# Reordering VectorE's small checks, splitting the last expert pair, and storing once in an eight-core Mamba and mixture-of-experts block

**Trace summary.** How to read it: one execution, slowest core, us unless ns; L and a number is a source line. 1 busy time by engine, 2 the same in 40 slices (tenths; PEclk the granted TensorE clock), 3 DMA queues, 4 the chain that set the end, 5 groups by cost and what they waited for, 6 DMA issues and landing times.

```text
span 75.7 us, 1388 instructions; the slowest of 8 cores (74.6 to 75.7 us)
## 1 busy us (share of the span) xinstructions
PE 64.0 (85%) x370; PEld 51.7 (68%) x370; DVE 50.7 (67%) x132; ACT 37.5 (50%) x77; POOL 26.4 (35%) x40
## 2 busy tenths in 40 slices
PE   2999999999999999159998998999999999973000
PEld 1346968885877587057776767999999899862000
DVE  0001298881589989999920289977997799898800
ACT  0612697649977966995002459332223998300000
POOL 4200000000857910830699999700000049820000
PEclk9999999999999999995599999999999999999955
DMA  0798999999200000000000000000000000000011
GB/s 0 202 209 214 261 360 360 351 282 331 87 9 4 0 0 0 0 0 0 0 4 0 0 0 0 9 0 0 0 0 4 0 9 0 0 0 0 4 47 40
DMA packets 1963, 5.28 MB, mean 70 GB/s; under 512 B 352, under 2 KB 1120, under 8 KB 1568
## 3 DMA queue, kind: packets, MB, share of 16 engines
q1 hardware_dynamic: 1520, 4.89, 20.8%
q10 hardware_dynamic: 432, 0.26, 1.9%
HBM read 5.02 MB, written 0.13 MB: 68 GB/s over the span
## 4 chain that ended last, share of the span: by engine, by line
PE 65%; DVE 17%; issue 9%; ACT 2%; DVEq 1%; ACTq 0%
PE bank L334 65%; DVE unrouted L1248 3%; DVE v_base L1033 2%; DVE t_direct L1105 2%; DVE h_hi L1263 1%; DVE h_lo L1265 1%; DVE work L1103 1%; DVE uB L1098 1%; DVE zC L1093 1%; DVE uC L1089 1%; DVE v_base L1040 1%; DVE xs L1261 1%; ACT sq L770 1%; DVE bound L958 1%; DVE unrouted L1254 1%
## 5 line engine op out<-in xcount | busy, mean ns | idle before, releaser
L334 PE MATMUL bank<-warm 128*128 128x512 bf16 x32 | 10.6, 472 | 1.4 <-DVE warm L1051 1.4
L334 PE MATMUL bank<-w_down,work 128*128 128x128 f32 x72 | 9.7, 278 | 0.5 <-DVE work L1232 0.4
L334 PEld LDWEIGHTS bank<-w_down,work 128*128 128x128 f32 x72 | 8.8, 191 | 0.9 <-issue 0.9
L786 ACT ACTIVATE work<-bank 128x512 f32<-128x512 f32 x9 | 5.5, 611 | 7.2 <-PE bank L334 7.2
L908 POOL TENSOR_TENSOR weighed<-weighed 128x512 f32<-128x512 f32 x3 | 3.9, 1301 | 13.2 <-ACT weighed L762 13.0
L900 POOL TENSOR_TENSOR w_gate_lo<-w_gate,w_gate_hi 128x384 fp32r<-128x384 f32 x6 | 6.4, 1059 | 3.8 <-DVE scale L1121 3.8
L334 PEld LDWEIGHTS bank<-warm 128*128 128x128 bf16 x32 | 3.6, 116 | 5.6 <-issue 3.7
L1232 DVE TENSOR_TENSOR work<-work,bank 128x512 f32<-128x512 f32 x9 | 6.1, 683 | 0.6 <-ACT work L786 0.6
L900 POOL TENSOR_TENSOR w_up_lo<-w_up,w_up_hi 128x384 fp32r<-128x384 f32 x6 | 6.2, 1030 | 0.0
L883 POOL TENSOR_SCALAR A_neg<-A_pos 128x32 f32<-128x32 f32 x1 | 0.3, 292 | 16.4 <-ACT A_pos L725 16.4
L762 ACT ACTIVATE weighed<-bank,combs 128x128 f32<-128x128 f32 x16 | 4.6, 426 | 1.1 <-DVE combs L1226 1.1
(11 more groups left out here) (195 smaller groups left out, 153.6 us busy)
## 6 DMA issues: line engine op xcount, KB each, us to landing
w_gate<-w_gate_in SPq DMA_DIRECT2D x1, 1152.0 KB, 7.7
w_up<-w_up_in SPq DMA_DIRECT2D x1, 1152.0 KB, 11.0
w_down<-w_down_in SPq DMA_DIRECT2D x1, 1152.0 KB, 13.4
lates<-lates_in SPq DMA_DIRECT2D x1, 272.0 KB, 5.8
setup<-setup_in SPq DMA_DIRECT2D x1, 263.0 KB, 3.4
w_mod<-w_mod_in SPq DMA_DIRECT2D x1, 256.0 KB, 5.6
projs<-projs_in SPq DMA_DIRECT2D x1, 144.0 KB, 5.5
x_sb<-x ACTq DMA_DIRECT2D x1, 128.0 KB, 3.1
```

Source lines behind the costliest of these rows:

```text
L334: return nc.tensor.matmul(out, lhsT, rhs, start=start, stop=stop)
L786: A(sg[:, q % SG_RING], ps_g[q % 2][:], ACT.Silu).then_inc(sg_ready, 1)
```

**Starting point.**

- time, median of 3 runs: 77.9 us (77.57 to 78.22)
- the profiled execution: its own time: 77.36 us
- its span on the slowest core (5): 75.7 us
- spans of the eight cores: 74.6 to 75.7 us
- granted TensorE clock by core: 0.922 to 0.967
- PE busy: 64.0 us (85%)
- DVE busy: 50.7 us (67%)
- ACT busy: 37.5 us (50%)
- POOL busy: 26.4 us (35%)
- largest shares of the chain that ended last: PE 65%, DVE 17%, issue 9%

**Reference program.**

```python
x = L0_attn_x                                                # (1, 2048, 128), float32
sa, ca, ga, sb, cb, gb = six vectors of 128 from silu(c) @ wmod   # ga, gb kept at 0.25 or more in size
h = layernorm(x) * (1 + ca) + sa
# Mamba block: in_proj, causal conv of 4 taps, silu, delta = softplus(...), then the scan
#   state[d, n] = exp(delta * A[d, n]) * state[d, n] + delta * B[n] * u[d];  y[d] = sum_n state[d, n] * C[n]
x = x + ga * ((y + u * D) * silu(res) @ out_proj_w.T)
h = layernorm(x) * (1 + cb) + sb
# 16 experts of 128, the best 2 of 4 groups, then the best 4 experts; and 2 shared halves
routed = sum_e combine[:, e] * (silu(h @ gate_w[e]) * (h @ up_w[e]) @ down_w[e])
x = x + gb * (routed + silu(h @ sh_gate_w) * (h @ sh_up_w) @ sh_down_w)
```

**Change tried.**

- `bound_u`'s two steps stand behind the near delta, ahead of `uB_far`, where they stood behind `t_direct`.
- `check_own` stands behind `check_pairs`, ahead of the tail; `check_decays` stands between the raw products 5 and 6, where it stood between 6 and 7.
- The down product of the last pair is made in halves: the second unit goes to bank 0 once the last SiLU has read it, and VectorE may weigh the first half before the second is there.
- One multiplication by the gate and one store of 256 tokens stand for two of each.
- SyncE and GpSimd give their branch to the end no hint.
- `WARM`, the counts of zero products, goes from [6, 2, 2, 2, 8] to [6, 3, 2, 4, 5]: entry 1 stands ahead of the skip products, 2 ahead of the `t_direct` products, 3 ahead of the `hz` products, 4 ahead of the router's logits.

```diff
--- before.py
+++ after.py
@@ -111,7 +111,7 @@
         return [buffer[:, int(end - w):int(end)] for w, end in zip(widths, ends)]
 
     x_all, mask_all = dram("x", [P, PADDED]), dram("mask", [P, PADDED])
-    out = nc.dram_tensor("out", [OWN, DM], F32, kind="ExternalOutput").ap().rearrange("(s p) d -> s p d", p=P)
+    out = nc.dram_tensor("out", [OWN, DM], F32, kind="ExternalOutput").ap().rearrange("(s p) d -> p s d", p=P)
 
     with ctx:
 
...
@@ -262,6 +262,10 @@
         def unit(q):
             return 2 * q
 
+        def down_bank(q, i):
+
+            return bank[0] if q == PAIRS - 1 and i == 1 else ps_down[(q - 1) % DOWN]
+
         def flat(ap):
             return ap.rearrange("p m l -> p (m l)")
 
...
@@ -284,7 +288,9 @@
             name = engine.engine.name
             engine.wait_ge(flag_ready, 1)
             failed = engine.value_load(flag[0:1, 0:1])
-            engine.br_cond(failed == 0, on_true=f"end_{name}", on_false=f"general_{name}").branch_hint(ahead)
+            over = engine.br_cond(failed == 0, on_true=f"end_{name}", on_false=f"general_{name}")
+            if ahead is not None:
+                over.branch_hint(ahead)
             with nc.body(f"general_{name}", valid_engines=[engine.engine]):
                 for r in range(1, CHUNKS + 1):
                     run(r)
@@ -299,9 +305,8 @@
                     sp.dma_start(dst[:], sources[name]).then_inc(done, 16)
 
                 def store(t):
-                    for s in range(SUB):
-                        sp.wait_ge(out_ready, t * SUB + s + 1)
-                        sp.dma_start(out[s], out_sb[:, s]).then_inc(out_done, 16)
+                    sp.wait_ge(out_ready, t + 1)
+                    sp.dma_start(out, out_sb[:]).then_inc(out_done, 16)
 
                 def run(r):
                     start_run(sp, r)
...
@@ -323,10 +328,9 @@
                 load(w_gate, "w_gate", w_big[0])
                 load(w_up, "w_up", w_big[1])
                 load(w_down, "w_down", w_big[2])
-                ahead = sp.mark_branch_hint_location()
                 store(0)
-                general_path(sp, run, ahead)
-                sp.wait_ge(out_done, SUB * 16)
+                general_path(sp, run, None)
+                sp.wait_ge(out_done, 16)
 
             @block.tensor
             def _(pe):
@@ -525,7 +529,10 @@
                         pe.wait_ge(summed, t * LAST_STEPS + 2 * SUB * (q - DOWN - WEIGHED))
                     for i in range(2):
                         for s in range(SUB):
-                            last = mm(tokens_of(ps_down[(q - 1) % DOWN], i * SUB + s), tokens_of(act_o[:, q], i * SUB + s), w_down[:, unit(q) + i])
+                            last = mm(tokens_of(down_bank(q, i), i * SUB + s), tokens_of(act_o[:, q], i * SUB + s), w_down[:, unit(q) + i])
+                        if q == PAIRS - 1 and i == 0:
+                            last.then_inc(last_half, 1)
+                            pe.wait_ge(sg_ready, (t + 1) * PAIRS)
                     last.then_inc(down_ps, 1)
 
                 def unrouted_sum(t):
@@ -918,9 +925,8 @@
                 gates()
                 products()
                 low_weights()
-                ahead = pool.mark_branch_hint_location()
                 tail(0)
-                general_path(pool, run, ahead)
+                general_path(pool, run, None)
 
             @block.vector
             def _(dve):
@@ -1094,6 +1100,8 @@
                     softplus_lost(NEAR)
                     softplus_base(NEAR)
                     softplus_delta(NEAR)
+                    bound_u(check, 0)
+                    bound_u(check, 1)
                     pe_wait("B_far")
                     V.tensor_mul(uB[:, :, SCANNED[FAR]], u[:, :, SCANNED[FAR]], both(ps_Bfar[:, 0:LENGTH[FAR]], LENGTH[FAR])).then_inc(
                         front_dve.step("uB_far"), 1)
@@ -1103,8 +1111,6 @@
                         V.tensor_mul(d_zero[:, :, at:at + LENGTH[part]], delta[:, :, SCANNED[part]], uB[:, :, SCANNED[part]]).then_inc(
                             front_dve.step(f"d_{PART[part]}"), 1)
                     V.tensor_mul(t_direct[:], delta[:, :, OWN_COLS], uzS[:]).then_inc(front_dve.step("t_direct"), 1)
-                    bound_u(check, 0)
-                    bound_u(check, 1)
                     own_wait("d_near")
                     for m in range(TILES):
                         act_wait(f"a_near{m}")
@@ -1120,6 +1126,7 @@
                     pool_wait("gates")
                     V.reciprocal(inv_gb, gb_bounded).then_inc(front_dve.step("inv_gb"), 1)
                     check_pairs(check)
+                    check_own(check)
 
                 class Router:
 
@@ -1233,10 +1240,13 @@
 
                 def weigh(t, q):
 
-                    dve.wait_ge(down_ps, t * (PAIRS - 1) + q)
                     if q == WEIGHED + 1:
                         dve.wait_ge(unrouted_ready, t + 1)
                     for i in range(2):
+                        if q == PAIRS - 1 and i == 0:
+                            dve.wait_ge(last_half, t + 1)
+                        else:
+                            dve.wait_ge(down_ps, t * (PAIRS - 1) + q)
                         for s in range(SUB):
                             at = (2 * (q - 1 - WEIGHED) + i) * SUB + s
                             if at == 4 * SUB:
@@ -1245,7 +1255,7 @@
                                 dve.wait_ge(summed, t * LAST_STEPS + at - SUB + 1)
                             cols, e = slice((i * SUB + s) * DM, (i * SUB + s + 1) * DM), 2 * (q - 1) + i
                             part = so_far[:, s * DM:(s + 1) * DM]
-                            V.scalar_tensor_tensor(part, ps_down[(q - 1) % DOWN][:, cols], combs[:, s, e:e + 1], part, ALU.mult, ALU.add).then_inc(
+                            V.scalar_tensor_tensor(part, down_bank(q, i)[:, cols], combs[:, s, e:e + 1], part, ALU.mult, ALU.add).then_inc(
                                 summed, 1)
 
                 def add_routed(t):
@@ -1283,10 +1293,8 @@
                     route_weights(t, steps)
                     raw(t, 5)
                     if t == 0:
-                        check_own(check)
+                        check_decays(check)
                     raw(t, 6)
-                    if t == 0:
-                        check_decays(check)
                     raw(t, 7)
                     weigh(t, WEIGHED + 1)
                     raw(t, 8)
@@ -1296,9 +1304,9 @@
                     if t == 0:
                         raise_flag()
                     weigh(t, WEIGHED + 4)
-                    for s in range(SUB):
-                        dve.wait_ge(summed, (t + 1) * LAST_STEPS - SUB + s + 1)
-                        V.tensor_mul(out_sb[:, s], so_far[:, s * DM:(s + 1) * DM], gb_row).then_inc(out_ready, 1)
+                    dve.wait_ge(summed, (t + 1) * LAST_STEPS)
+                    V.tensor_mul(out_sb[:], so_far.rearrange("p (s d) -> p s d", d=DM), gb_row.unsqueeze(1).broadcast_to([P, SUB, DM])).then_inc(
+                        out_ready, 1)
 
                 def run(r):
                     done = all_dve.sem
@@ -1405,7 +1413,7 @@
 
 
 CHECK_STEPS = 24
-WARM = [6, 2, 2, 2, 8]
+WARM = [6, 3, 2, 4, 5]
 
 
 def kernel(**inputs):
```

More of the change, by code:

```diff
@@ L247, in build_program @@
         down_ps, weighed_ready, routed_ready, acc_ready = sem("down_ps"), sem("weighed_ready"), sem("routed_ready"), sem("acc_ready")
-        unrouted_ready, summed, all_summed = sem("unrouted_ready"), sem("summed"), sem("all_summed")
+        unrouted_ready, summed, all_summed, last_half = sem("unrouted_ready"), sem("summed"), sem("all_summed"), sem("last_half")
         out_ready, out_done = sem("out_ready"), sem("out_done")
@@ L277, in start_run @@
             if r == 1:
-                engine.wait_ge(out_done, SUB * 16)
+                engine.wait_ge(out_done, 16)
             else:
@@ L312, in run @@
                         store(1)
-                        sp.wait_ge(out_done, 2 * SUB * 16)
+                        sp.wait_ge(out_done, 32)
                 at = (CHUNKS - 1) * VALID
```

**Forecast.** The prediction saw four engines handing work along a chain, with VectorE's sums setting the end. It summed 77.9 - 2.7 (norm) + 1.0 (router) - 1.3 (tail) - 0.1 (halves, store) = 74.8 us, range 73.6 to 76.3 us.

**Effect.** The edit saved 3.5% of the run time.

| | before | after |
|---|---|---|
| time, median of 4 runs | 78.06 us (77.57 to 78.74) | 75.24 us (74.78 to 76.00) |
| span of the slowest core | 75.7 us (core 5) | 73.2 us (core 0) |
| spans of the eight cores | 74.6 to 75.7 us | 71.7 to 73.2 us |
| granted TensorE clock by core | 0.922 to 0.967 | 0.959 to 0.990 |

The ratio is 0.965, with a 95% interval of 0.960 to 0.970: 2.8 us, or 3.5%, faster.

A forecast was written before the change was run, and what follows sets the result against it.

The forecast's parts named there:

- The norm 2.7 us earlier: Ahead of the norm: wait (2.4) and slow clock (1.2) gone, less 0.7 for zero products; 2.5 to 2.9 us earlier.
- the slow clock behind it: At the t_direct products: granted clock 0.66 in 33 to 38 us after TensorE's wait; its removal was counted at 1.2 us.
- 1.0 us given back in the router: In the router: more steps run beside GpSimd's low-part subtractions, which keep their absolute time; counted at +1.0 us.
- The forecast's strongest way to end slower: Router: nearly every small step waits for GpSimd, routing weights some 4 us late, TensorE stalls for banks; about 78.9 us.
- 1.3 us from the tail: In the tail: check ahead of GpSimd's sums leaves VectorE free when pairs arrive; its sums end 1.3 us earlier.
- 0.1 us for halves and one store together: At the kernel's end: the last pair's halves and the one store together were counted at 0.1 us saved.

**Why the prediction was right in its total, and where three of its steps were off.**

The main cause of the gain: **VectorE's small steps were taken out of the way of what waits for them, at both ends of the kernel, but in the middle GpSimd's subtractions held VectorE up and took much of the front's gain.** The kernel went from 78.06 to 75.24 us, where 74.8 us was forecast. By parts put back alone, the front's reordering is worth 1.0 us (and 2.7 us when GpSimd's later subtractions are left out), the check's place in the tail 1.2 us, and the single store 1.1 us. Each of the three has an uncertainty of 0.5 to 1 us, and they needn't add up to the 2.8 us of the whole.

- **The norm 2.7 us earlier: the mechanism right, the size neither constant nor reached on most cores.** The forecast took away TensorE's wait of 2.42 us for two bound steps and the slow clock behind it. On the slowest core the norm came 3.3 us earlier (37.31 us against 40.65). In the median of the eight cores it came 1.5 us earlier, because a wait of 0.8 us for the t_direct product was left, and 5 of 8 cores still had a granted clock of 0.66 to 0.69 in 33 to 38 us behind it. The forecast had not looked for that wait: with the bound steps ahead, the products of VectorE ran into GpSimd's own products of state 1 (two of them 1.83 us instead of 1.29).
- **1.0 us given back in the router: this step was mis-sized.** On the slowest core, what lay between the norm and the down product of pair 6 grew by 2.8 us (24.20 to 27.04). GpSimd's subtractions kept their absolute times, so the router, starting over 3 us earlier, had seven of its small steps lengthened beside them, to 0.43 to 1.05 us, instead of three: each ends just behind a subtraction of 1.0 us, even a step on 8 elements. The forecast named this and sized it too small, and it left out that the slow clock can follow TensorE's wait for the raw product of pair 1, which was 2.1 us here: the granted clock was 0.66 in 51 to 56 us. In the median of the eight cores, whose norm was only 1.5 us earlier, the same stretch grew by 0.6 us (24.2 to 24.8). The forecast also put at nothing the three fewer zero products ahead of the router's logits: eight took 1.91 us and five take 1.25, so the loss itself is some 0.7 us larger than the stretch shows. With the later subtractions left out, the steps behind the last of them took 0.16 us, no core waited for that product, and the kernel took 73.24 us. The subtractions were also cut into thirds: steps that took 1.03 and 1.05 us then took 0.50. So it is the end of GpSimd's operation that they wait for. The forecast's strongest way to end slower, about 78.9 us, was this same mechanism taken too far.
- **1.3 us from the tail, by moving the check of the decays ahead of GpSimd's sums: right in mechanism, 1.05 us in size.** The check's three tiny products took 0.32 us instead of 1.42, and the raw product of pair 7 started at 62.48 instead of 65.03 us. From the down product of pair 6 to the last multiplication it took 6.85 us before and 5.80 after on the slowest cores (1.05 us less). With the check back beside GpSimd's sums the kernel was 1.2 us slower. How much of it the halves of the last pair made is not shown.
- **0.1 us for halves and one store together: too small.** With two stores put back the kernel took 76.32 us, 1.1 us more. In the traces the stretch from the last multiplication to the end of the span shrank by 0.95 us on the slowest cores. In the median of the eight cores it shrank by 0.4 us against the kernel before, and by 0.8 us against the kernel with two stores put back. What the forecast put at next to nothing is the second store's issue on SyncE: it took 0.38 to 1.95 us before, and 1.95 on the slowest core.

That the total came within 0.5 us is in good part luck: on the slowest core the router's larger loss (1.8 us more than forecast) and the smaller gain of the tail (0.25 less) met a larger gain of the norm (0.6) and of the store (0.8 to 1.0). On most other cores a norm 1.2 us later than forecast met a smaller loss.

The Trainium skill, "SBUF — State Buffer", section "SBUF: two separate sides", states that VectorE and GpSimd share a pair of ports under an exclusive lock, held for the whole instruction, and that the loser "fully blocks". The traces agree: two steps with two inputs in SBUF end 0.03 us behind the end of a GpSimd subtraction, while the raw products, with one input in PSUM, take 0.67 to 0.69 us beside one.

**What to carry to other kernels.**

A step moved earlier is worth only what the work behind it can use: list what keeps its absolute time (here GpSimd's subtractions, to 48.5 us) and count how many more steps will now run beside it, each lengthened by up to one whole operation of the other engine. Tiny bookkeeping steps of VectorE belong where GpSimd is idle, and behind everything that another engine waits for. At the end of a kernel count the issues of stores, not only their bytes.

**What the runs showed of the hardware.**

- A VectorE step with two SBUF inputs waits for the end of the running GpSimd operation: it took up to 1.05 us beside subtractions of 1.0 us, 0.5 or less beside ones of 0.47, and 0.16 us with GpSimd idle, for the same 8 elements. A tensor_scalar step on 32 elements, with one input tensor in SBUF, waited too (0.77 and 0.98 us, and 0.18 with GpSimd idle). Not lengthened beside GpSimd were the reductions (0.67 to 0.69 us), the raw products (0.67 to 0.69 us) and a reciprocal of 32 elements (0.35 us with and without GpSimd).
- Shorter GpSimd operations back to back don't always let VectorE in between them: one step lasted 9.65 us, until the last of 36 subtractions was done, in a run where the same step took 0.59 to 0.64 us on the seven other cores. It is a tensor_scalar step with one input tensor in SBUF.
- The same wait of TensorE is not followed by the same clock everywhere. Behind the 0.8 us wait for t_direct, 5 of 8 cores had 0.66 to 0.69 in 33 to 38 us in the changed kernel's profiled run, and 1 of 8 in that of the kernel with GpSimd's later subtractions left out. From the first t_direct product to the norm's square it took 6.35 us on core 1, which had the slow clock, and 4.66 on core 0, which had not, so chance has a hand in which core is the slowest. It is the same with the wait for raw product 1, in the traces of the changed kernel and of those with the check and with the two stores put back: behind a wait of 2.1 us the clock was 0.66 in 51 to 56 us on 3 of 6 cores, and behind one of 1.5 us it was 1.00 on all 9.
- Two stores of 64 KB issued back to back on one queue: the first issue took 0.34 us, the second 0.38 to 1.95 us, depending on the core.
